# Folded spectrum tiles in the inverse transform, and offsets before value blocks in the sampling stage

## What was changed

In the inverse transform, VectorE first forms sums and differences of tiles j and j + 4 of the spectrum. These tiles lie 16 rows of frequencies apart, so that an even row of tokens needs only the sums and an odd row only the differences. Each matmul then makes one row of 32 tokens (32 columns of weights), with half as many spectrum tiles. In `samples`, the offsets of all tiles are computed and copied before any value block. ScalarE makes both halves of each value block's copy, six tiles ahead of the hat functions and two behind them, and VectorE makes none.

```diff
@@ DVE, behind the mixing loop
+            wait_alone(dve, c_f, T)
+            wait_alone(dve, c_xj, T + 1)
+            for r, F_ in enumerate((FR, FI)):
+                V.tensor_tensor(folded[0][r], F_[:, 0:T // 2, :], F_[:, T // 2:, :], ALU.add)
+                V.tensor_tensor(folded[1][r], F_[:, 0:T // 2, :], F_[:, T // 2:, :], ALU.subtract).then_inc(c_folded, 1)
@@ PE, inverse transform
-            pe.wait_ge(c_f, T)
+            pe.wait_ge(c_folded, 2)
...
-                    for r, spectrum in enumerate((FR, FI)):
-                        for j in range(T):
-                            mm = nc.tensor.matmul(bank(4 + s), dft[:, s, r, j, :], spectrum[:, j, :],
-                                                  start=(r == 0 and j == 0), stop=(r == 1 and j == T - 1))
+                    for r in range(2):
+                        for j in range(T // 2):
+                            for row in range(P // WW):
+                                mm = nc.tensor.matmul(bank(4 + s)[row * WW:(row + 1) * WW],
+                                                      dft[:, s, r, j, row * WW:(row + 1) * WW], folded[row % 2][r][:, j, :],
+                                                      start=(r == 0 and j == 0), stop=(r == 1 and j == T // 2 - 1))
@@ PE, samples
                     sampled(P_MISC[i % 2][:, 0:D_COLS], XS16, i * P, V_COLS, G_COL).then_inc(p_d, 1)
+                for i in range(T):
                     if not (isinstance(b, int) and b == 0 and i < 2):
-                        pe.wait_ge(p_vcp, T * b + i - 1)
-                        pe.wait_ge(p_vcv, T * b + i - 1)
+                        pe.wait_ge(p_vcp, 2 * (T * b + i - 1))
@@ ACT, samples
-                    if i >= VT or not isinstance(b, int):
-                        act.wait_ge(p_tab[i % VT], 16 * (T // VT * b + i // VT))
-                    act.wait_ge(p_v, 2 * (T * b + i) + 1)
-                    nc.scalar.activation(vt[i % VT][:, :, 0:2, :].rearrange("p g q c -> p q g c"),
-                                         bank(2 * (i % 2), 2 * G * GC).rearrange("p (q g c) -> p q g c", q=2, g=G),
-                                         ACT.Copy, scale=1.0 / X_SCALE).then_inc(p_vcp, 1)
                 act.wait_ge(p_dcp, T * (b + 1))
                 nc.scalar.activation(sg, D[:, :, OFF_SC:OFF_WT], ACT.Sigmoid).then_inc(p_sig, 1)
 
+                def table_tiles(tiles):
+                    for i in tiles:
+                        if i >= VT or not isinstance(b, int):
+                            act.wait_ge(p_tab[i % VT], 16 * (T // VT * b + i // VT))
+                        for half in range(2):
+                            act.wait_ge(p_v, 2 * (T * b + i) + half + 1)
+                            nc.scalar.activation(vt[i % VT][:, :, 2 * half:2 * half + 2, :].rearrange("p g q c -> p q g c"),
+                                                 bank(2 * (i % 2) + half, 2 * G * GC).rearrange("p (q g c) -> p q g c", q=2, g=G),
+                                                 ACT.Copy, scale=1.0 / X_SCALE).then_inc(p_vcp, 1)
+
+                table_tiles(range(EARLY_TILES))
                 act.wait_ge(p_frac, b + 1)
                 nc.scalar.activation(hat0, x0, ACT.Abs).then_inc(p_abs, 1)
...
+                table_tiles(range(EARLY_TILES, T))
@@ DVE, samples
-                for i in range(T):
-                    if i >= VT or not isinstance(b, int):
-                        wait_alone(dve, p_tab[i % VT], 16 * (T // VT * b + i // VT))
-                    dve.wait_ge(p_v, 2 * (T * b + i) + 2)
-                    V.tensor_scalar_mul(vt[i % VT][:, :, 2:4, :].rearrange("p g q c -> p q g c"),
-                                        bank(2 * (i % 2) + 1, 2 * G * GC).rearrange("p (q g c) -> p q g c", q=2, g=G),
-                                        1.0 / X_SCALE).then_inc(p_vcv, 1)
```

More of the change, by code:

```diff
@@ L66 @@
 RINGS = 4
+EARLY_TILES = 6
 F16_ROOM = 2.0 ** 14
@@ L176, in build @@
         FR, FI = one(T, B * C), one(T, B * C)
+        XL_flat = XL.rearrange("p b t c -> p (b t c)")
+        folded = [[XL_flat[:, r * (N // 2) * 4:(r + 1) * (N // 2) * 4].rearrange("p (j n) -> p j n", j=T // 2) for r in range(2)],
+                  [F_[:, 0:T // 2, :] for F_ in (FR, FI)]]
         dft = one(2, 2, T, P)
@@ L278, in build @@
                                                        sem("c_gri"), sem("c_xused"))
-        c_f, c_x = sem("c_f"), sem("c_x")
+        c_f, c_x, c_folded = sem("c_f"), sem("c_x"), sem("c_folded")
         c_link, r_link = sem("c_link"), sem("r_link")
@@ L290, in build @@
             sem("p_hat"), sem("p_done"))
-        p_low, p_vcv = sem("p_low"), sem("p_vcv")
+        p_low = sem("p_low")
         p_tab = [sem(f"p_tab{n}") for n in range(VT)]
@@ L382, in table_rows @@
                 for i in range(T):
-                    sp.wait_ge(p_vcp, T * b + i + 1)
-                    sp.wait_ge(p_vcv, T * b + i + 1)
+                    sp.wait_ge(p_vcp, 2 * (T * b + i + 1))
                     rows = slice(PAD + i * P, PAD + (i + 1) * P)
@@ L660, in samples @@
                 pe.wait_ge(p_dcp, T * (b + 1))
-                pe.wait_ge(p_vcp, T * (b + 1))
-                pe.wait_ge(p_vcv, T * (b + 1))
+                pe.wait_ge(p_vcp, 2 * T * (b + 1))
             def cover(b):
```

## What the kernel has to compute

```
x = x + conv(layer_norm(x))            # 8 images, 32x32 tokens, 64 channels
    # conv: a, b = gates(x) * spectrum of two 7x7 kernels; x_f = fft2(x)
    #       h = 0; 8 times: h = a*h + b*x_f; result = real(ifft2(h))
x = x + experts(layer_norm(x))         # 8 experts, the best two of each token
x = x + deformable(layer_norm(x))
    # v = x @ v_w + v_b                        (8 groups of 32 channels)
    # offsets, scale, weights = x @ q_w        (8 groups, 9 taps)
    # position = token + (offset + prior) * sigmoid(scale) * 6
    # bilinear sample of v at each position, weighted, summed over taps, @ out_w
x = x + experts(layer_norm(x))
```

## The kernel as it stood

| what | value |
|---|---|
| median of three executions | 2890.22 us (2888.91 to 2895.27) |
| the profiled execution | 2893.1 us |
| its span | 2891.3 us |
| TensorE (PE) busy | 2105.1 us (73%) |
| VectorE (DVE) busy | 1959.8 us (68%) |
| ScalarE (ACT) busy | 848.8 us (29%) |
| GpSimd (POOL) busy | 1402.0 us (48%) |
| chain that ended last | PE 33%, DVE 30%, issue 20%, POOLq 6%, POOL 5% |

### Its profile

The page is one execution under the profiler, slowest core; times in us unless marked ns, Lnnn a source line. Parts: engine busy times, 40 slices in busy tenths (PEclk is TensorE's granted clock), DMA queues, the critical chain, the costliest instruction groups (busy, mean ns, idle before and its releaser), DMA issues.

```text
span 2891.3 us, 60053 instructions
## 1 busy us (share of the span) xinstructions
PE 2105.1 (73%) x16418; PEld 1524.3 (53%) x16418; DVE 1959.8 (68%) x3387; ACT 848.8 (29%) x1308; POOL 1402.0 (48%) x1322
## 2 busy tenths in 40 slices
PE   3755597356858885888588858885888598858857
PEld 2433243255546654665466546564656466646745
DVE  6999705644577767766776687668766876687635
ACT  1333103200423332334233323432333143323122
POOL 0000003056655665666566656664666566645563
PEclk9877798667989997999799979997999798979968
DMA  5100110122232223222222232223222322232211
GB/s 115 44 29 29 34 73 4 73 53 55 58 100 58 62 58 100 64 62 58 97 64 60 60 98 61 61 63 96 58 63 72 92 56 61 58 100 51 61 49 26
DMA packets 148272, 183.23 MB, mean 63 GB/s; under 512 B 46573, under 2 KB 116635, under 8 KB 145677
## 3 DMA queue, kind: packets, MB, share of 16 engines
q0 software_dynamic: 42176, 85.49, 12.4%
q1 hardware_dynamic: 96320, 88.68, 9.5%
q10 hardware_dynamic: 9278, 3.84, 0.7%
HBM read 141.97 MB, written 35.92 MB: 62 GB/s over the span
## 4 chain that ended last, share of the span: by engine, by line
PE 33%; DVE 30%; issue 20%; POOLq 6%; POOL 5%; ACT 3%; DMA 2%; DVEq 2%; ACTq 0%; SPq 0%
PE psum L714 6%; PE psum L610 6%; POOL arena L463 5%; PE psum L727 4%; PE psum L594 4%; DVE arena L1416 4%; PE psum L556 4%; PE psum L581 3%; POOLq L476 2%; DVE arena L1387 2%; POOLq L487 2%; PE psum L619 2%; PE psum L697 1%; PE psum L582 1%; DVE arena L1340 1%
## 5 line engine op out<-in xcount | busy, mean ns | idle before, releaser
L463 POOL DMA_INDIRECT arena<-corner_table,arena x1299 | 1378.8, 1061 | 968.3 <-issue 951.6
L714 PE MATMUL psum<-ident,arena 128*128 128x128 f32 x4608 | 638.0, 297 | 228.3 <-DVE arena L1416 217.9
L1416 DVE TENSOR_TENSOR arena<-arena 128x1152 f32<-128x1152 f32 x480 | 624.3, 1354 | 151.3 <-POOLq L448 119.7
L714 PEld LDWEIGHTS psum<-ident,arena 128*128 128x128 f32 x4608 | 570.1, 155 | 283.0 <-issue 280.7
L956 ACT ACTIVATE arena<-psum 128x512 f32<-128x512 f32 x128 | 76.5, 598 | 995.7 <-PE psum L714 995.7
L900 ACT ACTIVATE arena<-psum,biasT,w1scale 128x512 f32<-128x512 f32 x512 | 355.0, 783 | 45.6 <-PE psum L594 44.8
L727 PE MATMUL psum<-arena 128*128 128x128 f16 x4608 | 276.1, 224 | 13.8 <-issue 12.5
L727 PEld LDWEIGHTS psum<-arena 128*128 128x128 f16 x4608 | 273.3, 101 | 16.6 <-issue 16.0
L610 PE MATMUL psum<-arena,w 128*64 128x512 f32 x1024 | 247.9, 605 | 0.0
L432 POOL MEMSET arena<- 128x17280 f32 x1 | 14.5, 14502 | 476.9 <-DVE scaling L1471 476.9
L594 PE MATMUL psum<-XT,w_high 128*128 128x512 f16 x512 | 200.7, 392 | 27.2 <-DVE X L1395 11.9
(11 more groups left out here) (237 smaller groups left out, 2702.6 us busy)
## 6 DMA issues: line engine op xcount, KB each, us to landing
corner_table<-arena SPq DMA_DIRECT2D x64, 512.0 KB
arena<-corner_table SPq DMA_DIRECT2D x512, 64.0 KB
arena<-corner_table,arena POOLq DMA_INDIRECT x1299, 2.7
arena<-c_dft SPq DMA_DIRECT2D x16, 1024.0 KB, 4.8
arena<-L_ffn_W ACTq DMA_DIRECT2D x4, 512.0 KB
out_dram<-X SPq DMA_DIRECT2D x8, 256.0 KB, 3.7
w<-L_ffn_W ACTq DMA_DIRECT2D x2, 512.0 KB
arena<-c_taps SPq DMA_DIRECT2D x1, 392.0 KB
```

Of the source, the lines that this page charges most:

```text
L463: pool.indirect_dma_start(out=ring[:, slot, k, :], out_offset=None, in_=table_rows_of[parity], in_offset=bass.IndirectOffsetOnAxis(ap=ista ...
L714: mm = nc.tensor.matmul(P_TA[g // 4][:, g % 4 * P:(g % 4 + 1) * P], prod[:, slot, k, :], ident[:, :], start=(k == 0), stop=(k == K - 1), i ...
L1416: V.tensor_tensor(prod[:, slot].rearrange("p k (q c) -> p (k q) c", q=4), ring[:, place].rearrange("p k (q c) -> p (k q) c", q=4), weights ...
```

## A guess before measuring

Both changed stages were taken to lie on the path, TensorE bounding the inverse transform and VectorE's late index work holding up sampling. 2890 - 42 - 74 = 2774 us; late gathers made it 2780, range 2750 to 2832.

## Timing with the edit

Change in run time: -3.6%.

| kernel | median us | ratio to before, 95% interval |
|---|---|---|
| before | 2890.94 | |
| changed | 2786.39 | 0.9641 (0.9623 to 0.9659) |

A forecast was written before the change was run, and what follows sets the result against it.

The forecast's parts named there:

- Both mechanisms: Inverse transform: four 32-column groups run side by side, about 60 us; sampling: offsets first starts VectorE's index work 9 us earlier.
- the first term: Inverse transform: 111.6 us becomes about 60 us of matmuls plus 9 us of VectorE folds, net 42 us less.
- the second: Sampling stages: VectorE starts index work 9 us earlier in each of eight images, 74 us less in all.
- what was given back: Gathers of the next tiles, wanted 9 us sooner, return some microseconds in some images, moving 2774 to 2780 us.
- ScalarE's twelve early copies: Sampling stage: copies take some 8 us, until about when the fractions for the hats are ready; nothing new waits.

## Looking back

### Why the prediction was right, and which terms were off

The prediction was 2780 us in a range of 2750 to 2832; 2786.39 was measured. Its sum was an inverse transform shorter by 42 us, eight sampling stages shorter by 9 us each, 74 in all, and 6 us given back. Both mechanisms are borne out. That the sum comes within 7 us of the measured time is in part luck: the first term was 4 us too small, the second 8 us too large, and what was given back has another cause than the one forecast.

**Main cause, sampling.** The larger part of the gain is that VectorE begins an image's index work earlier. It used to wait for the sigmoid, which stood behind all eight tiles' value blocks, and it had itself to copy half of those blocks; now the sigmoid needs the offsets alone, and ScalarE makes all copies. The eight stages, from ready tokens to the end of the index work, went from 396.2 to 330.2 us, and the wait between ready tokens and index work from 134.3 to 65.2 us over the images. Both halves of the edit are needed. With the folded transform in all of them, offsets first but half of the copies left on VectorE gave a ratio of 0.9893 to the kernel before, all copies on ScalarE in the old order gave 0.9898, neither gave 0.9835, and both gave 0.9641, with intervals of at most 0.0032 to either side. Each half alone costs 17 to 18 us, and together they save 56 (0.0194 of 2890).

**Second cause, inverse transform.** I forecast that four matmuls of 32 columns run side by side, 60 us for the transform and 9 for the folds. Measured were 57.1 and 8.9 us, against 111.6 us for the transform before. The first image's sampling starts 45.9 us earlier, and with this part alone the kernel took 47.5 us less. The order is what carries it: the same matmuls, one token row after the other, took 169.5 us, longer than the transform before. The Trainium skill, "TensorE: Matmul & The Clock Gate", section "Why this matters for your kernels", says to put each output of a small-M matmul at its own 32 partitions of PSUM, so that each gets its own column group and they run at once. The trace agrees: the weight loads of four records start together, every 0.43 us.

**The term that was too large.** The forecast of 9 us for a sampling stage came from one image, in which VectorE had waited 17.5 us. Over the eight images the wait was 15.8 to 18.0 us, 16.8 on average, and it became 8.2, which saves 8.6 each, 69 us in all. Behind it the index work itself grew by 3 us in eight images (265.0 against 261.9 us, the stages less the waits). So the stages gave 66 us, not 74. One image's row had stood for eight.

**A step that missed without harm.** I said that ScalarE's twelve early copies would be done about when the fractions of the positions, which its hat functions read, are ready, and that nothing new would wait. In one image the twelfth ended 9.1 us after VectorE's start instead of 8, because a table write had not yet freed its buffer (2.3 us), and the hat functions started 0.5 us late; over the images that delay was 0 to 0.7 us. VectorE wanted them 15.6 us after its start, as before the change, when they had been ready for 1.7 to 2.4 us, so it waited for none.

**What the sum didn't have.** The parts are not independent. Alone they save 47.5 and 76.9 us, together 104.5, so 20 us are lost between them. They show in the images' work outside the sampling stages, 1973.6 us with both against 1954.8 with the sampling part alone, from the same instructions (one profiled execution each). TensorE's granted clock goes the same way: 0.878 against 0.888 over the span. With two levels, full and half speed, that is 2784.8 x 0.122 x 2 = 679 us against 2809.4 x 0.112 x 2 = 629 us at 1.2 GHz, 50 us more. By the clock records 20 of them fall before the first sampling stage and 33 in the images' work outside the stages (403 against 371 us at 1.2 GHz), and the stages have 1 less. The clock is not the whole cause of such a difference: with the matmuls of the transform one token row after the other, this work took 1966.6 us, 11.8 more than with the sampling part alone, with only 5 us more at 1.2 GHz (376). With the images' start moved 47 us later by repeated folds it took 4.8 us less than in the changed kernel, though there the sampled values changed too. What causes the 20 us stays open. My forecast had 6 us given back, for gathers that would come late. VectorE's waits for gathers in fact fell from 119.7 to 109.4 us, and the work outside the stages still grew by 5.3 us, so the allowance came out about right by luck.

### What to carry to other kernels

When an engine's program has copies standing ahead of the work on the critical path, moving the producer earlier and moving the copies away are one change: test them together, since either alone can lose. In this kernel matmuls of 32 columns paid only where neighbours in the instruction stream write different groups of 32 columns, so put the index of the group in the innermost loop. Take a stage's price from all its repetitions, and measure two parts together as well as alone: here their savings missed the sum by 20 us, 0.7% of the kernel's time.

### What the runs showed of the hardware

- Four f32 records of 32 columns by 512, two on the sums and two on the differences, took the time of one record of 128 columns: 0.43 us. The 512 of them took 57.1 us at a granted clock of 0.96 in that stretch.
- With all matmuls of one token row before the next row's, the same records took 331 ns each (169.5 us/512). Within a row one record started every 0.43 us; at a change of row three, two and two started together.
- TensorE's granted clock in the sampling stage rose from 0.74 to 0.85 in one image when its idle part of the stage fell from 27 us of 50.4 to 15 us of 41.3. The Trainium skill, "TensorE: Matmul & The Clock Gate", section "What's actually happening", says that the throttled state is the default and activity releases it; the trace agrees in direction.
- The same image instructions took 1954.8, 1966.6 and 1973.6 us outside the sampling stages in three kernels that differ only in the transform ahead of them (one profiled execution each; the four executions of the changed kernel lie within 7.0 us of each other, those of the sampling part alone within 4.4).
